# Top-8 rounds over several partition spans, a router inside the query part, and a projection tile behind the next group's second query product

**Profiler page.** One profiled execution on the slowest core, in us unless ns is written; L12 is line 12 of the kernel. 1 busy time (PEld: TensorE's weight loads), 2 busy tenths in 40 slices (PEclk: granted clock), 3 DMA queues, 4 the chain that ended last, 5 costly groups with the idle time before them and its releaser, 6 DMA issues. The chain is left out here.

```text
span 629.5 us, 11927 instructions
## 1 busy us (share of the span) xinstructions
PE 564.8 (90%) x4467; PEld 519.9 (83%) x4467; DVE 330.6 (53%) x770; ACT 244.2 (39%) x495; POOL 212.4 (34%) x211
## 2 busy tenths in 40 slices
PE   5989899988799889988998796999869999999992
PEld 5989899787799789878988695455569999999991
DVE  3154240736305620466836785699726566566561
ACT  4461504046546663566456543312112322322310
POOL 0222313022750143004410343122273556555252
PEclk9999999999799967997799778569869999999997
DMA  8625121373132002300220003700018778777631
GB/s 317 202 73 184 51 101 51 142 207 68 51 76 54 2 3 55 70 1 0 56 56 15 0 0 102 195 8 20 14 51 219 196 210 221 207 212 215 187 94 15
DMA packets 28943, 63.00 MB, mean 100 GB/s; under 512 B 4452, under 2 KB 18468, under 8 KB 28900
## 3 DMA queue, kind: packets, MB, share of 16 engines
q1 hardware_dynamic: 24296, 58.91, 32.6%
q0 software_dynamic: 4608, 3.55, 3.4%
HBM read 51.82 MB, written 10.62 MB: 99 GB/s over the span
## 5 line engine op out<-in xcount | busy, mean ns | idle before, releaser
L1195 PE MATMUL bank<-xgm,wgm 128*128 128x144 f32 x384 | 82.2, 297 | 0.5 <-ACT xgm L1279 0.5
L1196 PE MATMUL bank<-xgr,wgr 128*128 128x144 f32 x384 | 79.8, 290 | 0.0
L1346 POOL DMA_INDIRECT out<-ys,idx x32 | 51.0, 1594 | 69.0 <-DMA out<-ys,idx 54.8
L750 PE MATMUL bank<-pt,vp 72*128 72x72 f32 x256 | 56.5, 319 | 12.9 <-ACT os L866 12.9
L905 POOL TENSOR_TENSOR pr<-pr,ri 72x288 f32<-72x288 f32 x32 | 21.2, 662 | 137.2 <-DVE ri L972 136.9
L1284 ACT ACTIVATE sl<-bank 128x288 f32<-128x288 f32 x48 | 19.7, 410 | 110.2 <-PE bank L1196 110.2
L1195 PEld LDWEIGHTS bank<-xgm,wgm 128*128 128x128 f32 x384 | 60.9, 194 | 1.0 <-ACT xgm L1279 0.7
L1196 PEld LDWEIGHTS bank<-xgr,wgr 128*128 128x128 f32 x384 | 61.4, 194 | 0.0
L750 PEld LDWEIGHTS bank<-pt,vp 72*128 72x128 f32 x256 | 47.8, 233 | 14.6 <-ACT os L866 9.9
L407 PE MATMUL bank<-xh,w1h 128*128 128x288 f32 x144 | 44.1, 307 | 7.2 <-DVE w1l L530 7.2
L1212 PE MATMUL bank<-wdh,ah 128*72 128x192 f32 x192 | 49.8, 259 | 0.7 <-DVE al L1403 0.7
(11 more groups left out here) (194 smaller groups left out, 1602.5 us busy)
## 6 DMA issues: line engine op xcount, KB each, us to landing
wgm<-in_Wgu SPq DMA_DIRECT2D x16, 768.0 KB, 5.3
wd<-in_Wd SPq DMA_DIRECT2D x16, 576.0 KB, 8.1
v_scratch<-vtok SPq DMA_DIRECT2D x9, 768.0 KB, 3.5
vp<-v_scratch SPq DMA_DIRECT2D x8, 864.0 KB
wgr<-in_Wgu SPq DMA_DIRECT2D x16, 384.0 KB, 6.8
xraw<-in_xT SPq DMA_DIRECT2D x3, 864.0 KB, 5.9
vtok<-in_W SPq DMA_DIRECT2D x6, 384.0 KB, 6.6
x3Tm<-in_Wqp SPq DMA_DIRECT2D x6, 384.0 KB, 3.4
```

Source lines behind the costliest of these rows:

```text
L750: pe.matmul(B[6][:, cs], vp[c][:, at:at + DM], pt[:, b % 2, cs], start=True, stop=True)
L1195: pe.matmul(o, wgm[u][:, f:f + 128], xgm[u][:, :], start=True, stop=False)
L1196: ins = pe.matmul(o, wgr[u][:, f:f + 128], xgr[u][:, :], start=False, stop=True)
L1346: pool.indirect_dma_start(out_rows, bass.IndirectOffsetOnAxis(ap=idx[:, h, e:e + 1], axis=0), ys[e % 2][:, h, :], None, compute_op=ALU.add ...
```

**Starting point.**

| | before |
|---|---|
| time, median of 3 runs | 634.66 us (631.87 to 636.04) |
| the profiled execution: its time, its span | 631.28 us, 629.5 us |
| mean granted TensorE clock | 0.912 |
| PE / DVE / ACT / POOL busy | 564.8 / 330.6 / 244.2 / 212.4 us |
| third stage, 395 to 456 us: PE / DVE / ACT / POOL busy | 58.28 / 50.83 / 14.99 / 14.09 us |
| granted clock there | 0.77 |

**Task.**

```python
tokens = patchify(x, 16)                                   # 32 images, 36 tokens each, N = 1152
h = relu(relu(tokens @ W1 + b1) @ W2 + b2)                 # D = 192
h = h + attn(layernorm(h))                                 # 8 heads of width 192
x = layernorm(h)                                           # then the expert part:
scores = sigmoid(x @ gate_weight.T)                        # 16 experts
topk_score, topk_ids = top_k(scores.T, 144)                # each expert picks 144 tokens of 1152
xg = x[topk_ids]
out = (silu(xg @ Wg.T) * (xg @ Wu.T)) @ Wd.T * topk_score[..., None]
y = zeros.at[topk_ids].add(out)
shared = silu(x @ Ws_g.T) * (x @ Ws_u.T) @ Ws_d.T
return h + y + shared
```

**Modification.** A round's state moves from one partition span to the next: `match_replace` writes the next state 32 partitions further on, so that one index search over the whole span answers for two rounds (half A) or four (half B). The flattened lists are put together by copies on ScalarE. The projection's last tile of a group stands behind the second query product of the next group, the turned tokens at ring position 14, and the router's product behind tile 16. The shared expert's gate and up products are split in five float32r passes, with the tokens and weights split on ScalarE and GpSimd. Two copies of the projection's split weights move to an earlier place in group 0, and the merge is reordered.

```diff
 class Pick:
     def steps(self, count):
-            if n % 3 == 0:
-                ins = dve.max(self.tops[:, rs8], self.scores)
-            elif n % 3 == 1:
-                ins = dve.max_index(self.topi[:, rs8], self.tops[:, rs8], self.scores)
-            else:
-                ins = dve.match_replace(self.scores, self.tops[:, rs8], self.scores, -1.0)
+            r, c = self.round % turns, self.round // turns
+            closes = r == turns - 1 or self.round == ROUNDS - 1
+            best = self.tops[self.rows(r), cs]
+            if self.phase == 0:
+                ins = dve.max(best, self.states[r])
+            elif self.phase == 1 and closes:
+                ins = dve.max_index(self.topi[:, cs], self.tops[:, cs], self.span)
+            else:
+                ins = dve.match_replace(self.states[(r + 1) % turns], best, self.states[r], -1.0)
...
-OWNER = "AAAAAAAADADADADADADADADA" + "AD"
+OWNER = "AAAAAAAADADADADADDADADAD"
+PROJECT_AT, TURN_AT, LOGITS_AT, SIGMOID_AT = 2, 14, 16, 17
-PICKS_2 = [0, 0, 3, 3, 3, 3, 3, 6]
-PICKS_3 = [3, 3, 2, 2, 2, 2, 6, 6]
+PICKS_2 = [0, 0, 2, 2, 2, 2, 2, 4]
+PICKS_3 = [2, 2, 2, 2, 2, 2, 6, 6]
+PICKS_RING = 4
+TURNS_A, TURNS_B = 2, 4
...
 # attention, TensorE
-                    for i in range(NQK):
+                    for k in range(NQK):
+                        if k == PROJECT_AT and not first:
+                            project(g - 1, 2, NB, 0, HEADS).then_inc(s_proj, 1)
+                        if k == TURN_AT and not first:
+                            x3_turn(g - 1, TURN_AT)
...
-                    if not first:
-                        x3_turn(g - 1, NQK)
+                        if k == LOGITS_AT and not first:
...
+                            logits(pe, B[1][:, 0:G], ds((g - 1) * G, G)).then_inc(s_rps, 1)
...
-                    project(g, 2, NB, 0, HEADS).then_inc(s_proj, 1)
...
 # shared expert, TensorE
                 def gate_up_sh(g, m):
+                    if m == 0:
+                        pe.wait_ge(s_x3lo, 2 * g + 2)
...
-                        pe.matmul(o, wsm[:, fs], xm, start=True, stop=False)
-                        ins = pe.matmul(o, wsr[:, fs], xr, start=False, stop=True)
+                        ins = in_parts(pe, o, (x3h[u][:, :], x3l[u][:, :], x3s[u][:, :]),
+                                       (wsh[:, fs], wsl[:, fs], wshh[:, fs], wsrl[:, fs]), True, True, w_stationary=True)
...
-                pe.wait_ge(s_ws, 2 * 16)
-                gate_up_sh(0, 0)
                 pe.wait_ge(s_xtok, NG * NT)
...
                 logits(pe, B[6][:, 0:G], slice(N - G, N)).then_inc(s_rps, 1)
+                pe.wait_ge(s_wslo, 2)
+                gate_up_sh(0, 0)
+                gate_up_sh(0, 1)
...
 # ScalarE, behind the last shared output
                 output_sh(NG - 1)
+                act.wait_ge(s_top, ROUNDS // TURNS_B * (2 * TURNS_B + 1))
+                for r in range(TURNS_B):
+                    flatten(flatB, topsB, TURNS_B, r, 0, ROUNDS // TURNS_B).then_inc(s_flat, 1)
...
 # GpSimd
+                pool.wait_ge(s_ws, 16)
+                pool.tensor_copy(wsh[:, :], wsm[:, :]).then_inc(s_wshi, 1)
+                pool.wait_ge(s_wsr, 32)
+                pool.tensor_copy(wshh[:, :], wsr[:, :]).then_inc(s_wshi, 1)
+                pool.wait_ge(s_wshi, 2)
+                pool.tensor_tensor(wsl[:, :], wsm[:, :], wsh[:, :].bitcast(F32), ALU.subtract).then_inc(s_wslo, 1)
+                pool.tensor_tensor(wsrl[:, :], wsr[:, :], wshh[:, :].bitcast(F32), ALU.subtract).then_inc(s_wslo, 1)
```

More of the change, by code:

```diff
@@ L88, with __init__, rows, picks @@
 class Pick:
-    def __init__(self, dve, scores, tops, topi, s_top):
-        self.dve, self.scores, self.tops, self.topi, self.s_top, self.n = dve, scores, tops, topi, s_top, 0
-    def steps(self, count):
-        dve = self.dve
-        for n in range(self.n, self.n + count):
-            rs8 = slice(8 * (n // 3), 8 * (n // 3) + 8)
-            if n % 3 == 0:
-                ins = dve.max(self.tops[:, rs8], self.scores)
-            elif n % 3 == 1:
-                ins = dve.max_index(self.topi[:, rs8], self.tops[:, rs8], self.scores)
-            else:
-                ins = dve.match_replace(self.scores, self.tops[:, rs8], self.scores, -1.0)
+    def __init__(self, dve, states, span, tops, topi, s_top):
+        self.dve, self.states, self.span, self.tops, self.topi = dve, states, span, tops, topi
+        self.s_top, self.n, self.round, self.phase = s_top, 0, 0, 0
+    def rows(self, r):
+        return slice(32 * r, 32 * r + E)
+    def steps(self, count):
+        dve, turns = self.dve, len(self.states)
+        for _ in range(count):
+            r, c = self.round % turns, self.round // turns
+            cs = slice(8 * c, 8 * c + 8)
+            closes = r == turns - 1 or self.round == ROUNDS - 1
[4 more added lines that the diff above has]
+                ins = dve.max_index(self.topi[:, cs], self.tops[:, cs], self.span)
+            else:
+                ins = dve.match_replace(self.states[(r + 1) % turns], best, self.states[r], -1.0)
+            self.phase += 1
+            if self.phase == (3 if closes else 2):
+                self.round, self.phase = self.round + 1, 0
+            self.n += 1
             ins.then_inc(self.s_top, 1)
-            dve.wait_ge(self.s_top, n + 1)
-        self.n += count
+            dve.wait_ge(self.s_top, self.n)
+def picks(turns):
+    return 2 * ROUNDS + -(-ROUNDS // turns) - 1
 def layer_norm(dve, link, src, ln, turn, s_var, s_std, s_xtok, spare):
@@ L197, in vit_moe_kernel @@
         sel = x3Tr128[DR:DR + E]
-        scA = sel[:, 0:NA]
-        topsA, topiA = sel[:, N - 2 * CAP:N - CAP], sel[:, N - CAP:N].bitcast(U32)
+        selA = x3Tr128[DR:DR + 32 + E]
+        statesA = [selA[32 * r:32 * r + E, 0:NA] for r in range(TURNS_A)]
+        pickA = selA[:, N - G:]
+        topsA = pickA[:, 0:8 * ROUNDS // TURNS_A]
+        topiA = pickA[:, CAP:CAP + 8 * ROUNDS // TURNS_A].bitcast(U32)
         s_watt = sem("s_watt")
@@ L288, in vit_moe_kernel @@
             s_id = sem("s_id")
+            s_zero = sem("s_zero0")
             s_x0 = sem("s_x0")
@@ L368, in _ @@
                 pool.memset(pspare[:, :], 0.0)
+                pool.memset(x3Tr128[DR:128, WC:], 0.0).then_inc(s_zero, 1)
+                pool.wait_ge(s_zero, 1)
                 pool.memset(gm[:, :], 0.0)
@@ L663, in bank, with place @@
                 return B[RING_BANKS[i % 4]]
+            def place(g, k):
+                return k if k < TURN_AT or (isinstance(g, int) and g == 0) else k + 2
             @block.sync
@@ L868, in group @@
                 def group(g):
[L869 to L872, removed]
-                            root(g - 1)
-                    if not isinstance(g, int):
-                        x3_main(g - 1, NQK)
+                    first = isinstance(g, int) and g == 0
+                    for k in range(NQK):
+                        if k == TURN_AT and not first:
+                            x3_rest(g - 1, TURN_AT)
+                        if OWNER[place(g, k)] == "A":
+                            ring_item(act, g, k, evac).then_inc(s_qka, 1)
+                        if k == 3 and not first:
+                            root(g - 1)
+                        if k == 9 and first:
+                            high_parts(act, NQC, proj_parts, 0)
+                        if k == SIGMOID_AT and not first:
+                            act.wait_ge(s_rps, g)
+                            act.activation(sel[:, ds((g - 1) * G, G)], B[1][0:E, 0:G], ACT.Sigmoid).then_inc(s_sc, 1)
                     for b in range(AHEAD):
                         exps(g, b)
-                    if isinstance(g, int):
-                        high_parts(act, NQC, proj_parts, 0)
+                    if first:
+                        high_parts(act, NQC + 1, proj_parts, 1)
                     for b in range(NB):
@@ L924, in _ @@
                     pool.memset(tile[DR:128], 0.0).then_inc(s_pad, 1)
-                lows = {1: (low_main, 0), 2: (low_rest, 0), 3: (low_main, 1), 4: (low_rest, 1)}
+                pool.wait_ge(s_pad, 4)
+                low_main(pool, NQC, proj_parts, 0)
+                low_rest(pool, NQC, proj_parts, 0)
+                lows = {1: (low_main, 1), 2: (low_rest, 1)}
                 for b in range(NB):
@@ L974, in group @@
                 def group(g, picks):
[L975 to L979, removed]
+                    for k in range(NQK):
+                        if k == TURN_AT and g > 0:
+                            x3_main(g - 1, TURN_AT)
+                        if OWNER[place(g, k)] == "D":
+                            ring_item(dve, g, k, evac).then_inc(s_qkd, 1)
+                        if g == NG - 1 and k >= NQK - PICKS_RING:
+                            first_picks.steps(1)
                     if g == 0:
@@ L1011, in vit_moe_kernel @@
             wsm = sb("wsm", [DM, 2 * F_SH])
-            wsr = sb("wsr", [DR, 2 * F_SH])
```

(162 more changed lines are left out.)

62 lines of the change are left out of this document (28 added, 34 removed).

**After the run.** The edit saved 6.5% of the run time.

| | before | after |
|---|---|---|
| time, median of 4 runs each | 634.84 us (631.87 to 636.04) | 593.9 us (591.94 to 601.41) |
| ratio | | 0.9351 (0.9304 to 0.9399) |
| the profiled execution: its time, its span | 631.28 us, 629.5 us | 591.94 us, 590.1 us |
| mean granted TensorE clock | 0.912 | 0.962 |
| up to attention | 131.3 us | 132.4 us |

The stages are cut by starts in the two traces: the first query product (131.32 and 132.44 us), the last close's first instruction on VectorE (387.32 and 368.98), the copy of the token numbers (455.92 and 417.30). Attention gives 19.5 us, the third stage 20.3 us; the rest moves by about 1 us either way.

A forecast was written before the change was run, and what follows sets the result against it. TensorE and VectorE were taken to end the third stage together, so the smaller saving counts: TensorE's net 11 us less 1.5, some 9.5. With attention's about 4 us less 1, it predicted 622 us, range 612 to 631.

The forecast's parts named there:

- attention, put at 4 us less 1: Attention groups: filled projection wait and no turn's wait at ring's end save about 4 us, less 1 for closer VectorE tile.
- what the forecast gave to that wait: Before a group's last projection tile: the 0.76 us wait is filled by two query products in three of four groups.
- fewer leftover top-8 steps in the third stage: VectorE behind attention: two instead of seven leftover steps of the first half, part of about 15 us saved.
- The third stage, put at 9.5 us: Shared expert beside last top-8 rounds: the smaller engine saving, net about 11 us, less about 1.5 us, gives some 9.5.
- The prices of a pass (0.13 us) and of a search: Third stage: a split TensorE pass costs 0.13 us; a VectorE search about 0.75 us with 0.08 us of load.
- TensorE's net 11 us: Shared expert on TensorE: 16.6 us or more from split products, against a first gate product about 7 us later.
- 1.5 us for the new copies: ScalarE's flattening copies, behind the last shared output and in front of the comparison, cost about 1.5 us.
- the 7 estimated: First gate product waits for the last group's close and GpSimd's weight split, an estimated 7 us later than before.
- the 16.6 us for shorter products at the full clock: Shared expert's 24 gate or up tiles: 0.67 instead of 1.36 us each, 0.7 x 24 = 16.6 us saved.
- the clock, named in the forecast and left without a number: Shared products on TensorE: more than 16.6 us saved where the clock is 1.2 GHz; down product 5.72, not 3.17 us.
- the forecast's 15 us: VectorE's top-8 work: 13 fewer searches (10.7 us), one replacement fewer and fewer leftover steps make about 15 us.
- The way to no gain that was named: Shared stage: fewer columns to stream keep TensorE at 1.2 GHz throughout, ending near 453 us; the time is 633 us.

**Why the prediction was right in direction, and wrong in size and on attention.**

The forecast was 622 us, a gain of about 13; the kernel took 593.9 us, a gain of 41, below the range of 612 to 631.

The two traces put 19.5 us of the gain in attention and 20.3 us in the third stage. The main cause in attention is that TensorE keeps its clock. The router's sigmoid and the copies of the projection's weights no longer stand on ScalarE between the batches of scores; with these alone put back, attention took 253.4 instead of 236.5 us. The main cause in the third stage is that the shared expert's products got short enough to let the top-8 rounds end the stage, and that these rounds started earlier and searched less often. With the fp32 products alone put back, the kernel took 618.8 us instead of 593.9; with a search for every round alone put back, 610.1 us.

**The step that failed first: attention, put at 4 us less 1.** The forecast priced TensorE's waits in front of the last projection tile and at the end of the ring (the 24 query and key tiles that open a group). It put the new place of the router and of the weight copies at nothing, as if ScalarE's work between the score batches had no price. It has: the sigmoid brings two table loads of 1.28 us there, TensorE waits 2.2 us, and its clock then stood at 1.2 GHz for 17 us in each of groups 1 and 2. With the router and the weight copies put back between the batches, all else as changed, the kernel took 609.6 us, 15.7 more; in the trace the wait was back, 10 us at 1.2 GHz behind it, and groups 1 and 2 were 4.9 and 4.1 us longer. With the projection tile alone put back it took 599.7 us; there these two groups were 1.0 and 0.9 us longer at full clock, about what the forecast gave to that wait. The page before showed the low clock in every group, and the forecast took it as given. Each digit is the clock in a slice of 15.7 us, in tenths; behind the first ten, the 7, the 67 and the two 77 lie in the four groups:

```profile
PEclk9999999999799967997799778569869999999997
```

The Trainium skill, "TensorE: Matmul & The Clock Gate", section "HAM oscillation — how this bites in real kernels", tells of a kernel whose waits for transfers throw the clock back to half; this trace shows the same behind a wait for ScalarE, with 2.2 us of waiting in front of 17 us at 1.2 GHz.

**It isn't the removal from between the batches as such.** In the kernel before, with the router moved alone to the place between the ring and the batches, the time was 631.7 us, 3 us less, and the clock fell after a wait of 1.85 us at the first batch. By this trace, the gain needs the loads to lie where TensorE still has products.

**Group 3 gave nothing.** It was 2.1 us longer than before in the trace of the changed kernel, and about 0.6 us longer in three experiments that left attention as changed. The forecast counted fewer leftover top-8 steps in the third stage as a gain, and gave no price to the four steps that now stand inside this group's ring. There TensorE waits 2.83 us for a copy behind them on VectorE, and later 2.45 us behind more such steps, and it spends about 14 us at 1.2 GHz.

**The third stage, put at 9.5 us: the mechanism was right, the terms were too small.** That the slower of the two engines sets the end was right: with the fp32 products back it took 618.8 us, with a search for every round back 610.1, with both 620.7, where a sum of the two losses would be 635. The prices of a pass (0.13 us) and of a search (0.76 us and 0.09 us of load) held. The forecast took the smaller saving, TensorE's net 11 us, less 1.5 us for the new copies. That term failed: TensorE was done 22.9 us sooner, counted from the start of the last group's close (its residual and layer norm). The first gate product came 6.2 us later, near the 7 estimated, and the 16.6 us for shorter products at the full clock stand. But the clock, named in the forecast and left without a number, gave about 9 us more. This is an estimate: 25.3 us of shared products at 1.2 GHz became 5.7, at the loss of 1 - 3.17 / 5.72 that the down product shows. And 3.5 us of turned tokens and router's product, which stood among the shared products, now stand ahead of them. On VectorE the forecast's 15 us were fewer searches, one replacement less and fewer leftover steps of the first half. The second half's rounds took 11.3 us less, as priced. They also began 7.6 us sooner, and not for want of leftover steps: in the kernel before, the last of these ended 1.5 us before the rounds could start. The rounds waited for the router's last product, which no longer stands behind shared products at 1.2 GHz.

**The way to no gain that was named** (1.2 GHz through the whole shared stage) did not come: TensorE was at 2.4 GHz from about 385 us until its shared products ended.

**Not settled:** of the 8.1 and 7.3 us in groups 1 and 2, some 2 us each are left when the router's 4.9 and 4.1 and the projection tile's 1.0 and 0.9 are taken off; the place of the turned tokens, the new order of the copies and the lighter picks of group 2 weren't tried by themselves. In group 0 the weight copies' share is about 3 us, by comparison with executions in which its clock fell too; that it did not fall in the changed kernel's trace, worth some 2.5 us, is luck. Why the clock falls in group 0, where no wait of 2 us comes first, stays open.

**What to carry to other kernels.**

Where TensorE's granted clock dips in the same place of every turn, look for the wait just in front of the dip and at who caused it: here 2.6 us of table loads on ScalarE cost 4 to 5 us per group, of which the wait itself was 2.2 us. Put an activation of another table where TensorE has products queued, not merely elsewhere. Work that is moved off one stage's end has a price where it lands: here top-8 steps among the copies that TensorE waits for. Where two engines end a stage together, shorten both, and look at what stands in front of the longer chain's start.

**What the runs showed of the hardware.**

- In groups 1 and 2 of the kernel before, TensorE stayed at 1.2 GHz for 17 us behind a wait of 2.2 us. With the router put back into the changed kernel it did so for 10 us behind the same wait. In the third stage before it did so for 29 us behind a wait of 4.6 us. It was busy nearly without a gap in all of these.
- The stretches differ between executions of the same instructions, and a wait of 2 us isn't needed for one: group 0 of the changed kernel had none, nor in one experiment that leaves group 0 as it is, while in three others it had 7 to 10 us of them, behind waits of 1.3 us at most.
- An index search of 576 columns costs nearly the same on 16 and on 128 partitions (743 and 763 ns), so that rounds spread over four spans share one search.
- A 128x288 product costs 0.68 us in fp32 and 0.13 us a pass in float32r at 2.4 GHz, so that five passes are half as long as two fp32 products.
